# Ten propagation hops on a dense count matrix: value parts as two 32-bit words, counts as bytes that are widened in a ring

## What was changed

The values are held as two 32-bit parts of type float32r: the upper part has the low twelve bits cut off by two shifts, the lower part is the rest. Both lie side by side, so a matmul streams 2 x 128 = 256 columns. The weights have to be of the same kind, so `counts` becomes an 8-bit float matrix in SBUF, and each column block of it ([128, 25 x 128]) is copied into one of four float32r buffers before its product: three of four by ScalarE, the fourth by GpSimd. A buffer is refilled once the product that read it has ended. The tail block, now 72 columns wide, is widened once. The update on VectorE has six operations in place of seven, and no reduction over the parts.

```diff
-    counts = c.sb(dense, "counts", [P, NB, N], bf16)
+    counts = c.sb(dense, "counts", [P, NB, NS], f8)
...
-        parts = [c.sb(ctx, f"parts{i}", [P, NB, PARTS * D], bf16) for i in range(2)]
+        parts = [c.sb(ctx, f"parts{i}", [P, NB, 2 * D], f32r) for i in range(2)]
+        wide = [c.sb(ctx, f"wide{k}", [P, NB, P], f32r) for k in range(B)]
+        wide_tail = c.sb(ctx, "wide_tail", [P, NB, TAIL_WIDE], f32r)
...
# TensorE, product(b, bank, old, r0, at)
+                    if bank == B:
+                        columns = wide_tail
+                    else:
+                        columns = wide[bank]
+                        if bank == B - 1:
+                            pe.wait_ge(pool_widened, at + 1)
+                        else:
+                            pe.wait_ge(widened, at * (B - 1) + bank + 1)
...
-                        last = nc.tensor.matmul(ps[bank][0:m, 0:PARTS * D], counts[:, k, columns], parts[old][:, k, :], start=(k == 0), stop=(k == NB - 1))
+                        last = nc.tensor.matmul(ps[bank][0:columns.shape[-1], 0:2 * D], columns[:, k, :], parts[old][:, k, :], start=(k == 0), stop=(k == NB - 1))
...
# ScalarE
+                for r in range(HOPS):
+                    for b in range(0 if r else B, NB - 1):
+                        if b % B < B - 1:
+                            act.wait_ge(summed, last_use(r, b))
+                            nc.scalar.copy(wide[b % B][:, :, :], column(b)).then_inc(widened, 1)
...
# GpSimd
+                for r in range(HOPS):
+                    for b in range(B - 1 if r else 2 * B - 1, NB - 1, B):
+                        pool.wait_ge(summed, last_use(r, b))
+                        nc.gpsimd.tensor_copy(wide[B - 1][:, :, :], column(b)).then_inc(pool_widened, 1)
...
# VectorE, update(b, bank, new, r0, m)
                     then(v.tensor_scalar(own[0:m, :], xb, one(c_x), None, ALU.mult))
                     dve.wait_ge(summed, r0 + b + 1)
-                    then(v.tensor_reduce(s_new[0:m, :], ps[bank][0:m, 0:PARTS * D].rearrange("p (t f) -> p f t", t=PARTS), AX, ALU.add))
-                    then(v.scalar_tensor_tensor(s_new[0:m, :], s_new[0:m, :], one(c_sum), own[0:m, :], ALU.mult, ALU.add))
-                    split_parts(then, b, new, m).then_inc(split, 1)
+                    then(v.scalar_tensor_tensor(own[0:m, :], ps[bank][0:m, D:2 * D], one(c_sum), own[0:m, :], ALU.mult, ALU.add))
+                    then(v.scalar_tensor_tensor(s_new[0:m, :], ps[bank][0:m, 0:D], one(c_sum), own[0:m, :], ALU.mult, ALU.add))
+                    then(v.tensor_scalar(cut[0:m, :].bitcast(i32), s_new[0:m, :].bitcast(i32), LOW_BITS, LOW_BITS, ALU.arith_shift_right, ALU.logical_shift_left))
+                    v.tensor_copy(at[:, 0:D], cut[0:m, :])
+                    v.tensor_tensor(at[:, D:2 * D], s_new[0:m, :], cut[0:m, :], ALU.subtract).then_inc(split, 1)
                     dve.wait_ge(split, NB + r0 + b + 1)
```

More of the change, by code:

```diff
@@ L54 @@
 u8 = mybir.dt.uint8
+f8 = mybir.dt.float8e4
+f32r = mybir.dt.float32r
 ALU = mybir.AluOpType
@@ L728, in spread @@
     return ap.rearrange("(o n) -> o n", o=1).to_broadcast([parts, n])
+TAIL_WIDE = 72
+NS = (NB - 1) * P + TAIL_WIDE
+assert P // 2 < TAIL_WIDE <= P and TAIL <= TAIL_WIDE
 FIELDS = 5
@@ L815, in _ @@
                 nc.gpsimd.memset(one[:, :], 1.0).then_inc(made, 1)
+                nc.gpsimd.memset(counts[:, :, N:], 0.0)
                 nc.gpsimd.memset(after[:, :], -3.0).then_inc(consts, 1)
@@ L823, in _ @@
                     pool.wait_ge(digits, 2 * b + 2)
-                    nc.gpsimd.tensor_copy(target(b, 3), digit(b, 3)).then_inc(unpacked, 1)
-                    nc.gpsimd.tensor_copy(target(b, 4), digit(b, 4)).then_inc(unpacked, 1)
+                    nc.gpsimd.tensor_copy(target(b, 3), digit(b, 3), saturate=False).then_inc(unpacked, 1)
+                    nc.gpsimd.tensor_copy(target(b, 4), digit(b, 4), saturate=False).then_inc(unpacked, 1)
             @block.sync
@@ L888, in unpack @@
                     for f in (0, 1, 2):
-                        nc.scalar.copy(target(b, f), digit(b, f)).then_inc(unpacked, 1)
+                        nc.scalar.copy(target(b, f), digit(b, f), saturate=False).then_inc(unpacked, 1)
                 for b in range(NB):
@@ L1001, in _, with last_use, column @@
                 then(v.tensor_tensor(c.general[:, :], total[0:1, 1:2], c.uneven[:, :], ALU.max))
+LOW_BITS = 12
+WIDE = 4
+CHUNK = NB // 5
 def propagate_dense(c, counts):
     nc = c.nc
-    PARTS = 3
-    B = 4
+    B = WIDE
     STEPS = (NB - 1) // B
     with ExitStack() as ctx:
-        parts = [c.sb(ctx, f"parts{i}", [P, NB, PARTS * D], bf16) for i in range(2)]
+        parts = [c.sb(ctx, f"parts{i}", [P, NB, 2 * D], f32r) for i in range(2)]
+        wide = [c.sb(ctx, f"wide{k}", [P, NB, P], f32r) for k in range(B)]
+        wide_tail = c.sb(ctx, "wide_tail", [P, NB, TAIL_WIDE], f32r)
         norm, c_sum, c_x = (c.sb(ctx, n, [P, NB]) for n in ("norm", "c_sum", "c_x"))
         c_h, tmp = c.sb(ctx, "c_h", [P, NB]), c.sb(ctx, "hop_tmp", [P, NB])
-        s_new, left = c.sb(ctx, "s_new", [P, D]), c.sb(ctx, "left", [P, D])
-        own = c.sb(ctx, "own", [P, D])
+        first, cut_first = c.sb(ctx, "first", [P, 2, CHUNK, D]), c.sb(ctx, "cut_first", [P, CHUNK, D])
+        s_new, own, cut = (cut_first[:, i, :] for i in range(3))
         norm_tiles = NormTiles(c, ctx, "hop_norm")
         ps = c.banks(ctx, "hop_ps", B + 1)
[L1023 to L1026, removed]
+        step, summed, split, normed, scaled, widened, pool_widened, tail_widened = (
+            c.sem(f"hop_{n}") for n in ("step", "summed", "split", "normed", "scaled", "widened", "pool_widened", "tail_widened"))
+        chunks = [(b, b + CHUNK) for b in range(0, NB, CHUNK)]
+        def last_use(r, b):
+            return r * NB + b - B + 1 if b >= B else r * NB + b - B
+        def column(b):
+            return counts[:, :, b * P:b * P + (P if b < NB - 1 else TAIL_WIDE)]
         with every_engine(nc) as block:
@@ L1029, in _, with product @@
             def _(pe):
-                def product(b, bank, old, r0, m):
+                def product(b, bank, old, r0, at):
                     pe.wait_ge(split, r0 + NB + b - B + 1)
+                    if bank == B:
[6 more added lines that the diff above has]
+                            pe.wait_ge(widened, at * (B - 1) + bank + 1)
                     for k in range(NB):
@@ L1036, in product, with hop @@
                             pe.wait_ge(split, r0 + k + 1)
-                        columns = ds(b * P, m) if m == P else slice(b * P, b * P + m)
-                        last = nc.tensor.matmul(ps[bank][0:m, 0:PARTS * D], counts[:, k, columns], parts[old][:, k, :], start=(k == 0), stop=(k == NB - 1))
+                        last = nc.tensor.matmul(ps[bank][0:columns.shape[-1], 0:2 * D], columns[:, k, :], parts[old][:, k, :], start=(k == 0), stop=(k == NB - 1))
                     last.then_inc(summed, 1)
-                def hop(old, r0, at):
-                    with pe.Fori(at, STEPS) as i:
+                def hop(old, r0, at0, start):
+                    with pe.Fori(start, STEPS) as i:
                         for k in range(B):
[L1043 to L1047, removed]
+                            product(i * B + k, k, old, r0, at0 + i)
+                    product(NB - 1, B, old, r0, None)
+                for n, (lo, hi) in enumerate(chunks):
+                    pe.wait_ge(split, n + 1)
                     for b in range(B):
-                        last = nc.tensor.matmul(ps[b][:, 0:PARTS * D], counts[:, k, b * P:(b + 1) * P], parts[0][:, k, :], start=(k == 0), stop=(k == NB - 1))
-                        if k == NB - 1:
+                        if n == 0:
+                            if b == B - 1:
+                                pe.wait_ge(pool_widened, 1)
+                            else:
+                                pe.wait_ge(widened, b + 1)
+                        for k in range(lo, hi):
+                            last = nc.tensor.matmul(ps[b][:, 0:2 * D], wide[b][:, k, :], parts[0][:, k, :], start=(k == 0), stop=(k == NB - 1))
+                        if hi == NB:
                             last.then_inc(summed, 1)
                 pe.wait_ge(split, NB)
+                pe.wait_ge(tail_widened, 1)
                 pe.nop(nofuse=True)
-                hop(0, 0, 1)
+                hop(0, 0, 0, 1)
                 pe.wait_ge(split, 2 * NB - 2)
                 pe.nop(nofuse=True)
-                hop(1, NB, 0)
+                hop(1, NB, STEPS, 0)
                 with pe.Fori(1, HOPS // 2) as r2:
@@ L1062, in _ @@
                         pe.nop(nofuse=True)
-                        hop(old, r0, 0)
+                        hop(old, r0, (r2 * 2 + old) * STEPS, 0)
             @block.scalar
             def _(act):
+                nc.scalar.copy(wide[0][:, :, :], column(0)).then_inc(widened, 1)
                 act.wait_ge(normed, 1)
```

(41 more changed lines are left out.)

## The program it belongs to

```python
def _L0_gnn_ref(h, norm, src, dst):
    h0 = h
    for _ in range(10):
        hs = h * norm
        msgs = hs[src]
        agg = jax.ops.segment_sum(msgs, dst, num_segments=h.shape[0])
        h = agg * norm * (1.0 - 0.1) + h0 * 0.1
    return h

deg = jnp.maximum(jax.ops.segment_sum(jnp.ones(dst.shape, jnp.float32), dst, num_segments=3125), 1.0)
x = _layernorm(x + _L0_gnn_ref(x, deg[:, None] ** (-0.5), src, dst), axis=-1)
...
```

## The kernel as it stood

| | us |
|---|---|
| median of three runs | 4127.06 (4121.0 to 4127.67) |
| profiled execution, its own time | 4113.29 |
| its span | 4111.5 |
| first and last matmul of the hops, start | 269.8 and 1294.0 |
| PE busy in 800 to 1000 | 200.00 of 200 |
| DVE busy in 800 to 1000 | 109.81 of 200 |
| ACT and POOL busy in 800 to 1000 | 0.00 |
| granted TensorE clock in 800 to 1000 | 1.00 |

### Its profile

One profiled execution on the slowest core, in us unless ns is written; L12 is line 12 of the kernel. 1 busy time (PEld: TensorE's weight loads), 2 busy tenths in 40 slices (PEclk: granted clock), 3 DMA queues, 4 the chain that ended last, 5 costly groups with the idle time before them and its releaser, 6 DMA issues.

```text
span 4111.5 us, 49514 instructions
## 1 busy us (share of the span) xinstructions
PE 2547.3 (62%) x14597; PEld 1798.1 (44%) x14598; DVE 2114.2 (51%) x5736; ACT 728.2 (18%) x1115; POOL 1746.9 (42%) x1837
## 2 busy tenths in 40 slices
PE   5879999999997465655446555542333333544445
PEld 3546666666664344444334433332232323444444
DVE  8975555555554465655445555551322223444445
ACT  5850000000001132222213222210000011222211
POOL 2210000000001666666465555536666656666661
PEclk9989999999999666666667766675656666666667
DMA  2000000000002444444334434321121223333331
GB/s 64 1 1 0 0 0 0 0 0 0 0 0 82 133 118 122 122 122 109 106 110 127 125 114 119 106 71 46 49 53 50 57 63 106 109 113 111 106 103 41
DMA packets 139378, 283.87 MB, mean 69 GB/s; under 512 B 35751, under 2 KB 79123, under 8 KB 139155
## 3 DMA queue, kind: packets, MB, share of 16 engines
q0 software_dynamic: 77760, 204.68, 18.2%
q1 hardware_dynamic: 24603, 53.25, 4.1%
q10 hardware_dynamic: 36864, 24.07, 1.9%
HBM read 255.10 MB, written 27.01 MB: 69 GB/s over the span
## 4 chain that ended last, share of the span: by engine, by line
PE 17%; issue 16%; POOL 13%; another core or an unknown queue 10%; DVE 9%; ACT 2%; DMA 1%; ACTq 0%; DVEq 0%; POOLq 0%
POOL t_rows L2265 9%; PE t_sum_ps L1996 7%; PE t_sum_ps L2645 3%; POOL t_rows L1896 3%; PE t_product_ps L1665 2%; PE t_small_ps L2624 1%; DVE t_rows L2078 1%; DVE t_stage L2669 1%; DVE t_onehot L1824 1%; DVE t_stage L2674 1%; DVE t_rows L2696 1%; PE t_small_ps L1966 0%; POOL t_rows L2594 0%; PE t_product_ps L1590 0%
## 5 line engine op out<-in xcount | busy, mean ns | idle before, releaser
L1896 POOL DMA_INDIRECT t_rows<-gat_table,t_src x880 | 840.5, 955 | 546.9 <-issue 253.3
L1038 PE MATMUL hop_ps<-parts,counts 128*128 128x384 bf16 (+1 forms) x6150 | 1003.3, 326 | 2.2 <-DVE parts L1099 2.2
L1038 PEld LDWEIGHTS hop_ps<-parts,counts 128*128 (+1 forms) x6150 | 603.4, 98 | 402.2 <-issue 10.2
L1996 PE MATMUL t_sum_ps<-t_rows,t_onehot 128*128 128x264 f32 x1760 | 542.2, 468 | 226.4 <-issue 162.4
L1996 PEld LDWEIGHTS t_sum_ps<-t_rows,t_onehot 128*128 128x128 f32 x1760 | 406.8, 235 | 336.4 <-issue 254.6
L2265 POOL DMA_INDIRECT t_rows<-rel_table_b,t_rel x440 | 419.0, 952 | 260.1 <-issue 128.4
L2594 POOL DMA_INDIRECT t_rows<-kv_table_b,t_src x440 | 417.7, 949 | 253.2 <-issue 126.8
L1465 POOL IOTA t_node<- 128x1 f32 x1 | 0.1, 132 | 1040.4 <-POOLq L106 1040.4
L2286 PE MATMUL t_sum_ps<-t_rows,t_onehot 128*128 128x128 f32 x880 | 169.9, 355 | 321.1 <-DMA t_rows<-rel_table_b,t_rel 235.2
L2286 PEld LDWEIGHTS t_sum_ps<-t_rows,t_onehot 128*128 128x128 f32 x880 | 154.6, 263 | 337.3 <-issue 334.1
L2645 PE MATMUL t_sum_ps<-t_rows,t_onehot 128*128 128x136 f32 x880 | 192.3, 370 | 160.2 <-issue 156.4
(11 more groups left out here) (366 smaller groups left out, 3020.0 us busy)
## 6 DMA issues: line engine op xcount, KB each, us to landing
t_dst_wide<-dst_row SPq DMA_DIRECT2D x72, 576.0 KB
t_rows<-gat_table,t_src POOLq DMA_INDIRECT x880
rel_table_b<-t_stage ACTq DMA_DIRECT2D x25, 512.0 KB
t_rows<-rel_table_b,t_rel POOLq DMA_INDIRECT x440
t_rows<-kv_table_b,t_src POOLq DMA_INDIRECT x440
gat_table<-t_own ACTq DMA_DIRECT2D x10, 520.0 KB, 6.7
kv_table_b<-t_fresh ACTq DMA_DIRECT2D x5, 512.0 KB
out<-x SPq DMA_DIRECT2D x6, 256.0 KB
```

The source lines that it names most:

```text
L1038: last = nc.tensor.matmul(ps[bank][0:m, 0:PARTS * D], counts[:, k, columns], parts[old][:, k, :], start=(k == 0), stop=(k == NB - 1))
L1896: c.nc.gpsimd.indirect_dma_start(t.rows[:, slot(k), 0:FW], None, self.table, bass.IndirectOffsetOnAxis(ap=t.src[:, k:k + 1], axis=0)).then ...
L1996: product = c.nc.tensor.matmul(t.pa[b % 2][:, 0:RW], t.onehot[:, hot_at(k), :], t.rows[:, slot(k), :], start=(n == 0), stop=(n == len(ks) ...
```

## Timing with the edit

New time over old: 0.939, so faster.

The changed kernel took 3866.78 us (median of 8 runs, 3856.09 to 3875.26), the kernel before 4117.06 us (median of 8 runs, 4110.18 to 4127.67): a ratio of 0.939 with a 95% interval of 0.9373 to 0.9407, so 250 us were saved. The profiled execution after took 3869.24 us, with a span of 3866.8 us.

What follows compares the result with a forecast made beforehand. TensorE alone was taken to bound the hops: 4127 - 299 (hops from 1018 to 719) + 5 = 3833 us, less some 5 for the ramp and 8 for spacing, so 3820 us, range 3760 to 3905 us.

Steps and rivals of the forecast that it cites:

- the 5 us that it allowed for GpSimd and VectorE slowing each other: In the hops, GpSimd and VectorE may slow each other; some 5 us were added against a saving of 299 us.
- TensorE alone bounds the hops, before and after: In the ten hops TensorE never idles; 6250 matmuls, 0.163 us apart, make 1018 us on the path that sets the end.
- A spacing of 0.115 us: Matmuls of the hops follow each other every 0.115 us, so 2.9 us for a product and 719 us for the hops.
- A spacing nearer to 0.11 us in part of the hops, worth 8 us more: In part of the hops the matmuls' spacing is nearer to 0.11 us, which saves some 8 us more.
- The columns alone make the saving: In the hops, streaming 256 columns instead of 384 cuts the spacing to two thirds, 0.109 us, by columns alone.
- VectorE close to the product's length: VectorE's update in each block of the hops takes 2.6 to 2.9 us in all, just at the product's length.
- The casts hide: In the hops, ScalarE's casts (8.7 of 11.5 us) and GpSimd's one copy (7.9 of 8.7 us) both hide behind products.
- A ramp that gives back 5 us: A ramp that streams fewer columns gives back some 5 us.
- Two cycles a column for float32r: Rival in the hops: float32r matmuls take 0.213 us, hops 1333 us, ending at 4440 us; chance of slower 0.10.

## Review

### Why the prediction was mostly right

The main cause of the measured outcome: TensorE bounds the ten hops with hardly a gap, and its 6250 matmuls went from one every 0.1626 us to one every 0.1200 us, because each streams 256 columns instead of 384. That is 266 us; the time of the hops outside this even stream grew by some 8.6 us, which makes the 257.6 us by which the hops shrank in the traces, and the kernel's time fell by 250 us. That the columns do it at one cycle each is shown from both sides: the changed kernel made to stream 384 columns takes 0.1732 us a matmul and 4195 us, and bf16 matmuls at fixed weight addresses take 0.1626 us with 384 and 0.1094 us with 256 columns.

"From a register" means, as in the kernel before, that the loop over the blocks keeps the address of the weights in a register; "fixed" that it is written in the instruction. Two bf16 parts keep fewer bits of each value than three.

| operands, weight address | 256 columns | 384 columns |
|---|---|---|
| bf16, from a register | 0.1339 us, 3941 us | 0.1626 us, 4117 us (the kernel before) |
| bf16, fixed (part of the counts left out) | 0.1094 us, 3792 us | 0.1626 us, 4125 us |
| float32r, fixed | 0.1200 us, 3867 us (the changed kernel) | 0.1732 us, 4195 us |

The forecast was a saving of 307 us, from 4127 to 3820; 250 were measured, from 4117 to 3867. Of the 57 us between them, 33 are the spacing, 8 a second fall of the spacing that was added on and did not come, and 14 the start of the hops; the 5 us that it allowed for GpSimd and VectorE slowing each other go against these. The other 7 lie outside the hops, where the same code differs by more than that from trace to trace.

Point by point:

- **TensorE alone bounds the hops, before and after.** Right, but for the first two hops. It was busy 200.00 of 200 us in the changed kernel too.
- **A spacing of 0.115 us.** The forecast took a value between the 0.109 us of the columns alone and the some 0.12 us that it read from a row of four f32 matmuls with 128 columns. This is the term that was mis-sized: it is 0.120 us, so 750 us for the hops instead of 719. The cost of 32-bit operands was taken as 6 ns above the columns' 0.109 us and is 10.6 ns, at 256 columns and at 384 alike. That the row pointed at 0.12 us may be luck: it had another type and half the columns, and no run ties the two together. Blocks with weights only 72 columns wide ran at (2.94 - 0.141) / 24 = 0.1166 us with 256 columns, 3.4 ns less, but at 0.174 us with 384, no less than the others; so where the 10.6 ns come from stays open.
- **A spacing nearer to 0.11 us in part of the hops, worth 8 us more.** It did not occur. The spacing was 0.120 us in each stretch from 400 to 1000 us, and only the one block in 25 with narrow weights was below.
- **The columns alone make the saving.** Right as a sum, but it missed a part of the change that it needs. Two bf16 parts with weights at an address from a register took 0.134 us and 3941 us; the same at fixed addresses 0.109 us and 3792 us; and three parts don't care (4125 against 4129 us in the same runs). A register operation of 46 ns before every weight load is covered by matmuls 0.163 us apart and not by matmuls that could follow each other at 0.109 us; why its 46 ns cost 24.5 was not taken apart. The change went round this because its widened weights lie in four buffers. Without that, fewer columns would have brought some 180 us with lighter operands, and float32r pays some 75 us for its operands and casts against bf16 with two parts at fixed addresses.
- **VectorE close to the product's length.** The forecast was 2.6 to 2.9 us for an update, though the terms that it lists (two operations of 0.35 us, three or four of 0.23 to 0.29, a pause of 0.5) add up to only 1.9 to 2.4. An update took about 2.3 us of the product's 3.0 us when nothing held it. In every fourth block GpSimd's cast held the cut for 2 us; the turning PSUM banks absorbed it, except in the first two hops.
- **The casts hide.** Right from the third hop on, and for the time as measured: with all refills left out the kernel takes 3866.77 us, and the spacing is 0.1198 us. But their last matmul then starts 768.0 us after the end of the edge count and not 777.0. With the refills TensorE waited 4.1 us in the first two hops for values from VectorE, which GpSimd's casts were holding up, and 1.2 us for a cast of ScalarE. The 5 us allowed for GpSimd and VectorE slowing each other had the right mechanism. ScalarE's 2.86 us for one cast was forecast as 2.9; GpSimd's 2.86 us as 7.9. The 7.9 us came from casts of bytes to bf16 that took 1576 ns for 640 elements; why the rate didn't carry over is not shown (the cast of the same size on the next line took 812 ns in the same trace).
- **A ramp that gives back 5 us.** Wrong by 14 us. The time of the hops outside the even stream grew from 18.4 us (1034.6 - 6250 x 0.1626) to 27.0 us (777.0 - 6250 x 0.1200). Of these 8.6 us, 4.9 lie ahead of the looped products (the first four blocks are multiplied ahead of the loop): GpSimd's first casts held VectorE's first operations for 4.1 us, and TensorE waited another 2.3 us for a cast of ScalarE behind its first ten matmuls. It also ran longer at the lower clock: its granted clock was 0.50 (1.2 GHz) until 282 us and 1.00 from 285, 11 us after its first matmul, where in the kernel before it was 1.00 from 276, 6 us after. The other 3.7 us come behind that, where the first two hops have the 4.1 us of waits for VectorE named above. With GpSimd's first casts held back until VectorE had its first results (the norm of each node) the hops took 4.9 us less.
- **Two cycles a column for float32r**, the way in which it would have been slower, with 4440 us: it did not occur; 384 columns took 53.2 ns more than 256, one cycle for each of the 128.

The Trainium skill, "TensorE: Matmul & The Clock Gate", section "Back-to-back issue gap", gives 262 cycles for an isolated warm matmul of 256 columns, which is 109 ns; the stream of the bf16 kernel at fixed addresses agrees with 0.1094 us. The same page of the Trainium skill, section "Weight-path perf modes — Fast Weight Load (FWL) and DoubleRow", says that the fast weight load is off for FP32, with which the traces agree in kind: a load of 128 columns lasts 98 ns in bf16 and 192 ns in float32r.

### What to carry to other kernels

Where TensorE streams without a gap, the price of a split into parts is its columns: two 32-bit parts at 0.120 us beat three bf16 parts at 0.163 us, although 32-bit operands cost 10.6 ns a matmul. When a matmul is made shorter, look for what its old length covered, first of all for register operations on the queue of the weight loads: they cost nothing at 384 columns and 24.5 ns at 256. Weights staged in a small ring of buffers have fixed addresses, and idle engines can fill the ring for little (9 of 777 us here); but look at what GpSimd's casts do to VectorE, above all at the start, where TensorE waits for VectorE's results.

### What the runs showed of the hardware

- A weight address in a register puts one FUSED_REGOPS of 46 ns in front of each weight load. Its cost is hidden by a stream of 384 columns (0.1626 us a matmul with it and without it) and is 0.1339 - 0.1094 = 0.0245 us a matmul at 256.
- A cast on GpSimd holds VectorE operations that have all their operands in SBUF until it ends. In the stretch of the hops it looks like this (timeline of the changed kernel):

```profile
611.15 2.86 POOL L1123 CAST wide<-counts 128x3200 fp32r<-128x3200 fp8e4 x1 [9.14 <-PE hop_ps L1063]
611.33 0.35 DVE L1154 SCALAR_TENSOR_TENSOR cut_first<-hop_ps,c_sum,cut_first 128x128 f32<-128x128 f32 x1 [0.97 <-PE hop_ps L1063]
611.72 0.35 DVE L1155 SCALAR_TENSOR_TENSOR cut_first<-hop_ps,c_sum,cut_first 128x128 f32<-128x128 f32 x1
612.10 1.99 DVE L1156 TENSOR_SCALAR cut_first<-cut_first 128x128 int32<-128x128 int32 x1
614.12 8.86 ACT L1114 CAST wide<-counts 128x3200 fp32r<-128x3200 fp8e4 x3 [3.14 <-PE hop_ps L1063]
```

The cast ends at 614.01 us and the cut at 614.09 us. The two operations that read the sums in PSUM keep their 0.35 us while the cast runs, and none of them took more than 0.354 us in all ten hops; the next one, which has only SBUF operands, takes 1.99 us instead of 0.23. ScalarE's casts, which run right after, hold nothing. It is so wherever the two meet in the changed kernel's trace: 61 VectorE operations with only SBUF operands started during a cast of GpSimd, and each ended 0.04 to 0.15 us behind it; 100 that read PSUM did so and took 0.35 us. The Trainium skill, "GPSIMD Engine Reference", section "Specifications", has GpSimd share its SBUF interfaces with VectorE, with contention for VectorE instructions in a 2-port mode or with two SBUF inputs. The trace agrees that the kind of operand decides, though it doesn't show in which mode an operation ran, and adds that the small operation waits for the whole rest of the cast; the longest took 2.91 us.

- The layers behind the hops, unchanged code, took between 2815 and 2837 us in the traces of these runs (2817.5 before, 2828.9 after, 2830.5 with three parts at fixed addresses, where the hops end at the same time as before). A difference of 5 to 10 us in the whole time is not seen in one execution.
